# First sequence prepared during the weight loads, fewer clears ahead of attention, attention loops written out

## The edit

The first sequence's `x_ahead` is loaded at the very start; its statistics, normalisation and turns move from the second block into the first. The weight loads are split into those that the first block needs (`first_loaded`) and the rest. The semaphores' starting counts are given by ScalarE instead of SyncE. In the third block the spare rows of `k_stack` are written once, as a 32-bit pattern of two bfloat16 ones; those of `q_stack` are cleared by GpSimd; TensorE's first maxima do not wait for the clears. The loops of the third block are Python loops on all five engines.

```diff
+            first_loads = [
+                (xn[:, 0:KC, :], w_ffn.rearrange("(o p) n -> p o n", p=P)),
+                (b_qk[:], b_attn[0:2 * D].rearrange("(c p) -> p c", p=P)),
+                (w_attn_sb[:], w_attn.rearrange("(k p) n -> p k n", p=P)),
...
                 def _(sp):
+                    sp.dma_start(x_ahead[:], x_view[0]).then_inc(sem["x_ahead_loaded"], 16)
+                    for dst, src in first_loads:
+                        sp.dma_start(dst, src, allow_slow_non_contiguous=True).then_inc(first_loaded, 16)
                     sp.wait_ge(prep, 1)
                     for dst, src in loads:
                         sp.dma_start(dst, src, allow_slow_non_contiguous=True).then_inc(weights_loaded, 16)
-                    for name in STEPS:
-                        sp.sem_inc(sem[name], CREDIT)
...
+                @block.scalar
+                def _(act):
+                    for name in STEPS:
+                        act.sem_inc(sem[name], CREDIT)
+
+                    act.wait_ge(sem["small1"], at("small1", 0, SMALL))
+                    for t in range(NT):
+                        nc.scalar.activation(x_ahead[:, t, :], x_ahead[:, t, :], ACT.Identity,
+                                             bias=small1[:, 0, NT + t:NT + t + 1],
+                                             scale=small1[:, 1, NT + t:NT + t + 1]).then_inc(sem["applied0"], 1)
...
                     done(nc.vector.memset(b_att_h[:], 0.0))
-                    dve.wait_ge(weights_loaded, 16 * len(loads))
-
+                    nc.vector.memset(stats1[:], 1.0).then_inc(stats_made, 1)
+                    dve.wait_ge(stats_made, 1)
+                    dve.wait_ge(sem["x_ahead_loaded"], at("x_ahead_loaded", 0, 16))
+                    for t in range(NT):
+                        nc.vector.bn_stats(stats1[:, NT + t, :], x_ahead[:, t, :]).then_inc(sem["stats0"], 1)
+                    dve.wait_ge(sem["stats0"], at("stats0", 0, NT))
+                    small_chain(dve, 0, "small1", stats1, small1)
+
+                    dve.wait_ge(first_loaded, 16 * len(first_loads))
...
                 def _(pe):
                     pe.wait_ge(consts_made, 2)
+                    for u in range(NU):
+                        pe.wait_ge(sem["applied0"], at("applied0", 0, 2 * u + 2))
...
-                    load_ahead(0)
                     load_x(0)
                     load_ahead(1)
...
                     load_v(0, 0)
+                    sp.wait_ge(q_cleared, 1)
                     rows(0, 0)
                     body(0, 0, tiles=False, ffn=False)
                     body(1, 1, ffn=False)
-                    with sp.Fori(1, n_seq // 2 - 1) as r:
+                    for r in range(1, n_seq // 2 - 1):
                         body(2 * r, 0)
                         body(2 * r + 1, 1)
...
-                    pe.wait_ge(prep_b, N_PREP_B)
                     for k in FIRST_ITEMS:
                         max_item(0, k)
                     max_turn(0, 0)
+                    pe.wait_ge(prep_b, N_PREP_B)
...
-                    with pool.Fori(0, n_seq) as s:
+                    nc.gpsimd.memset(q_stack[STACK:P, :, :], 0.0).then_inc(q_cleared, 1)
+                    for s in range(n_seq):
                         for y in range(NG * NSET):
...
-                    made(nc.vector.memset(q_stack[STACK:P, :, :], 0.0))
-                    made(nc.vector.memset(k_stack[STACK:P, :, :], 0.0))
-                    dve.wait_ge(prep_b, 2)
-                    made(nc.vector.memset(k_stack[STACK:ROWS, :, :], 1.0))
+                    made(nc.vector.memset(k_stack[STACK:P, :, :].bitcast(F32), ONES))
```

More of the change, by code:

```diff
@@ L178, in build_program @@
         weights_loaded = ctx.enter_context(nc.semaphore("weights_loaded"))
+        first_loaded = ctx.enter_context(nc.semaphore("first_loaded"))
         consts_made = ctx.enter_context(nc.semaphore("consts_made"))
@@ L307, in build_program @@
             b_rows = rest[0:B3, 0, 0:2 * D].rearrange("p (b d) -> p b d", b=2)
+            first_loads = [
+                (xn[:, 0:KC, :], w_ffn.rearrange("(o p) n -> p o n", p=P)),
+                (b_qk[:], b_attn[0:2 * D].rearrange("(c p) -> p c", p=P)),
+                (w_attn_sb[:], w_attn.rearrange("(k p) n -> p k n", p=P)),
+                (b_v[:], b_attn[2 * D:3 * D].rearrange("(c p) -> p c", p=P)),
+                (w_proj_sb[:], w_proj.rearrange("(k p) n -> p k n", p=P)),
+                (b_rows[:, 0, :], b_ffn.partition_broadcast(B3)),
+                (b_rows[:, 1, :], b_proj.partition_broadcast(B3)),
+            ]
             loads = [
                 (w_in_sb[:], w_in.rearrange("(k p) n -> p k n", p=P)),
+                (conv_sb[:], conv_w.rearrange("(c p) a t -> p c (a t)", p=P)),
                 (w_x_sb[:, :, 0:2 * DS], w_x.rearrange("(c p) n -> p c n", p=P)),
@@ L314, in build_program @@
                 (w_out_sb[:], w_out.rearrange("(c p) n -> p c n", p=P)),
[L315 to L318, removed]
                 (b_dt_sb[:], b_dt.rearrange("(c p) -> p c", p=P)),
                 (d_sb[:], d_param.rearrange("(c p) -> p c", p=P)),
[L321 to L324, removed]
             ]
@@ L356, in _ @@
                     made(nc.gpsimd.memset(xc_pad[:], 0.0))
+                @block.scalar
[8 more added lines that the diff above has]
+                    for u in range(NU):
+                        act.wait_ge(sem["turned0"], at("turned0", 0, u + 1))
+                        nc.scalar.activation(xt0[:, :, 2 * u * P:2 * (u + 1) * P],
+                                             ps[:, Z_BANK[u % 2], :].rearrange("p (k t) -> p k t", k=KC),
+                                             ACT.Identity).then_inc(sem["feature_major0"], 1)
                 @block.vector
@@ L412, in _ @@
                     pe.wait_ge(consts_made, 2)
+                    for u in range(NU):
+                        pe.wait_ge(sem["applied0"], at("applied0", 0, 2 * u + 2))
+                        if u >= 2:
+                            pe.wait_ge(sem["feature_major0"], at("feature_major0", 0, u - 1))
+                        for k in range(KC):
+                            for a in range(2):
+                                last = nc.tensor.transpose(ps[:, Z_BANK[u % 2], (2 * k + a) * P:(2 * k + a + 1) * P],
+                                                           x_ahead[:, 2 * u + a, k * P:(k + 1) * P], ident[:])
+                        last.then_inc(sem["turned0"], 1)
                     pe.wait_ge(prep, PREP_TURN)
@@ L656, in body @@
                             qk(s - 1, 4, front)
[L658 to L662, removed]
                     body(0, late=False, back=False)
@@ L838, in body @@
                             qk_hi(s - 1, 4)
-                    apply(0, 0, range(NT))
-                    feature_major(0, 0, range(NU))
                     body(0, late=False, back=False)
@@ L1011, in body @@
                             qk_rest(s - 1, 4)
[L1013 to L1016, removed]
                     stats_ahead(1)
@@ L1037, in build_program @@
             prep_b = middle.enter_context(nc.semaphore("prep_b"))
+            q_cleared = middle.enter_context(nc.semaphore("q_cleared"))
             q_stack = msb("q_stack", [P, NH, T], BF16)
@@ L1056, in build_program @@
             m_rows = msb("m_rows", [2 * GH * NT, P], BF16)
-            N_PREP_B = 6
+            N_PREP_B = 4
+            ONES = float(np.array([0x3f803f80], np.uint32).view(np.float32)[0])
             with nc.Block() as block:
@@ L1289, in _ @@
                     max_turn(0, 0)
+                    pe.wait_ge(prep_b, N_PREP_B)
                     body(0, 0, tiles=False, ffn=False)
                     body(1, 1, ffn=False)
-                    with pe.Fori(1, n_seq // 2 - 1) as r:
+                    for r in range(1, n_seq // 2 - 1):
                         body(2 * r, 0)
@@ L1388, in _ @@
                     body(1, 1, ffn=False)
-                    with act.Fori(1, n_seq // 2 - 1) as r:
+                    for r in range(1, n_seq // 2 - 1):
                         body(2 * r, 0)
@@ L1529, in _ @@
                     body(1, 1, ffn=False)
-                    with dve.Fori(1, n_seq // 2 - 1) as r:
+                    for r in range(1, n_seq // 2 - 1):
                         body(2 * r, 0)
```

## The computation

```python
x = x + mamba(layernorm(x))      # W_in, causal convolution, scan over time, gate, W_out
x = x + ffn(layernorm(x))        # 256x256, both operands rounded to 6 bits per block of 32
x = x + attention(layernorm(x))  # 16 heads of 16, causal softmax
x = x + ffn(layernorm(x))
```

## Baseline

| | before |
|---|---|
| median of 3 runs | 3851.21 us |
| profiled execution's own time | 3853.31 us |
| its span | 3851.6 us |
| TensorE busy | 3557.9 us, 92% |
| VectorE busy | 3230.1 us, 84% |
| ScalarE busy | 2381.1 us, 62% |
| GpSimd busy | 340.7 us, 9% |
| mean granted TensorE clock | 0.973 |
| instruction queues | 300 packets, 3.84 MB |

### One profiled run, no edit

The page is one execution under the profiler, slowest core; times in us unless marked ns, Lnnn a source line. Parts: engine busy times, 40 slices in busy tenths (PEclk is TensorE's granted clock), DMA queues, the critical chain, the costliest instruction groups (busy, mean ns, idle before and its releaser), DMA issues.

```text
span 3851.6 us, 72093 instructions
## 1 busy us (share of the span) xinstructions
PE 3557.9 (92%) x21704; PEld 1941.3 (50%) x21960; DVE 3230.1 (84%) x5945; ACT 2381.1 (62%) x4226; POOL 340.7 (9%) x523
## 2 busy tenths in 40 slices
PE   5899999999999997599999999999999999999997
PEld 2555555555555554244455455444544544545544
DVE  4899999999999987788888887887887887888884
ACT  4566666666666663176666666665665666666663
POOL 0000000000000000011111111111111111111110
PEclk9999999999999998699999999999999999999998
DMA  2122222222222212544433343343244333444311
GB/s 79 36 80 77 84 90 85 85 77 80 77 77 98 78 67 92 86 75 77 73 68 62 74 84 55 64 84 70 54 80 73 62 75 67 74 74 80 55 24 44
DMA packets 160076, 278.86 MB, mean 72 GB/s; under 512 B 26912, under 2 KB 77280, under 8 KB 151584
## 3 DMA queue, kind: packets, MB, share of 16 engines
q1 hardware_dynamic: 159776, 275.02, 31.1%
HBM read 172.18 MB, written 101.71 MB: 71 GB/s over the span
## 4 chain that ended last, share of the span: by engine, by line
PE 45%; DVE 9%; issue 4%; ACT 1%; DVEq 0%; POOL 0%; ACTq 0%; DMA 0%; another core or an unknown queue 0%; POOLq 0%; SPq 0%
PE ps L1175 12%; PE ps L1136 11%; PE ps L1158 10%; DVE m_part L1429 5%; PE ps L1219 3%; PE ps L1201 3%; PE ps L1140 2%; PE ps L1184 1%; ACT prob L1340 1%; PE ps L199 1%; DVE xn_c L267 1%; DVE xq_c L262 1%; PE ps L1192 0%; PE ps L1210 0%; DVE k_stack L1520 0%
## 5 line engine op out<-in xcount | busy, mean ns | idle before, releaser
L1340 ACT ACTIVATE prob<-ps 128x512 f32<-128x512 f32 (+1 forms) x2432 | 1269.6, 579 | 745.6 <-PE ps L1158 535.2
L1429 DVE TENSOR_REDUCE m_part<-ps 128x1 f32<-128x512 f32 (+3 forms) x2432 | 1448.8, 655 | 286.1 <-PE ps L1136 140.0
L1136 PE MATMUL ps<-k_stack,q_stack 96*128 96x512 bf16 (+3 forms) x3072 | 858.5, 334 | 91.0 <-DVE ps L1523 42.5
L1158 PE MATMUL ps<-q_stack,k_stack 128*128 128x512 bf16 (+3 forms) x2816 | 734.1, 323 | 7.6 <-ACT prob L1340 2.2
L1413 POOL TENSOR_SCALAR_AFFINE_SELECT prob<-prob 128x512 f32<-128x512 f32 x512 | 333.8, 664 | 3442.8 <-ACT prob L1340 3442.8
L1175 PE MATMUL ps<-prob,v_sb 128*17 128x512 f32 (+3 forms) x6144 | 584.2, 499 | 42.8 <-issue 27.6
L1136 PEld LDWEIGHTS ps<-k_stack,q_stack 96*128 96x128 bf16 x3072 | 290.2, 98 | 406.0 <-DVE m_part L1429 228.6
L484 PE MATMUL ps<-xt,w_in_sb 128*128 128x512 f32 x1024 | 464.2, 600 | 5.2 <-ACT xc_pad L705 3.7
L1158 PEld LDWEIGHTS ps<-q_stack,k_stack 128*128 128x128 bf16 x3072 | 270.0, 98 | 276.8 <-ACT prob L1340 85.9
L1140 PE MATMUL ps<-mask_qk,ident_h 128*128 128x128 bf16 x2048 | 397.1, 222 | 0.0
L1175 PEld LDWEIGHTS ps<-prob,v_sb 128*17 128x17 f32 x6144 | 142.3, 97 | 326.4 <-issue 241.3
(11 more groups left out here) (139 smaller groups left out, 4204.8 us busy)
## 6 DMA issues: line engine op xcount, KB each, us to landing
parts_dram<-part SPq DMA_DIRECT2D x192, 256.0 KB, 2.1
q_stack<-parts_dram SPq DMA_DIRECT2D x384, 128.0 KB, 4.3
k_stack<-parts_dram SPq DMA_DIRECT2D x384, 128.0 KB, 6.4
v_dram<-v_aug SPq DMA_DIRECT2D x16, 1088.0 KB, 4.2
v_sb<-v_dram SPq DMA_DIRECT2D x16, 1088.0 KB, 5.8
x_ahead<-in_L_attn_a_x SPq DMA_DIRECT2D x16, 1024.0 KB, 5.2
x_res<-in_L_attn_a_x SPq DMA_DIRECT2D x16, 1024.0 KB, 7.5
mid_dram<-x_mid SPq DMA_DIRECT2D x16, 1024.0 KB, 5.0
```

Of the source, the lines that this page charges most:

```text
L1136: last = nc.tensor.matmul(out_cols, q_stack[0:STACK, h, qt * P:(qt + 1) * P], k_stack[0:STACK, h, seg * BANK:seg * BANK + w], start=True, ...
L1158: last = nc.tensor.matmul(ps[:, E_BANK[x % 3], m * w:(m + 1) * w], k_stack[:, h, kb * P:(kb + 1) * P], q_stack[:, h, q0:q0 + w], start=Tru ...
L1340: nc.scalar.activation(prob[:, y % PROBS, j * PACK[i]:(j + 1) * PACK[i], 0:w], ps[:, E_BANK[x % 3], 0:PACK[i] * w].rearrange("p (h q) -> p ...
L1429: nc.vector.tensor_reduce(m_part[:, seg, j:j + heads, qt], src, axis=AX.X, op=ALU.max, negate=True).then_inc(sem["max_read"], 1)
```

## On the chip

The edit saved 2.2% of the run time.

The changed kernel takes 3766.39 us (median of 4 runs, 3765.74 to 3767.23) against 3850.36 us for the kernel before on the same chip (4 runs, 3847.52 to 3852.32): ratio 0.9783, 95% interval 0.9766 to 0.98. The profiled execution took 3767.23 us with a span of 3765.4 us. The forecast was 3769 us.

A forecast was written before the change was run, and what follows sets the result against it. Steady work was taken as unchanged, with gains only where TensorE stands still: 15 (start) + 25 (middle) + 37 (jumps) + 5 (crossings inside the loop body) = 82 us; 3851 - 82 = 3769 us, range 3752 to 3790.

The forecast's parts named there:

- Jumps of the loop: Third block's loop: five crossings over backward jumps exceed straight code by some 37 us, nearly all of which should come back.
- The term for the crossings inside a pass of the loop: Crossings inside the third block's loop body, 1 to 3 us longer than straight ones: perhaps 5 us more back.
- TensorE standing still: Whole kernel: steady work stays; the change acts at four places where TensorE stands still, 82 us in sum.
- The strongest way to a slower kernel: Third block: straight stream not fetched in time, twelve bodies each stall 9 us, about 3882 us; slower given 0.03.
- Start: First sequence's load, statistics and turns move into the first block: 17 us back, less about 2, so 15 us.
- The expected delay: Start: second sequence's load comes behind another and its statistics precede VectorE's first convolution, costing about 2 us.
- Opening of the attention block: Third block's start: VectorE's three clearing passes before the first maxima become one of 6.88 us; gain 25 us.
- The step that failed: Third block's start: first stack loads land about when VectorE is free, leaving perhaps 9.5 us with clears and short wait.

## Review

### Why the time fell as forecast, and which terms of the sum were off

The main cause is the loops of the attention block. Written out alone, in the kernel before, they took it from 3852.35 to 3805.09 us, 47.3 us of the 84 us that the whole change brought; put back into the changed kernel they cost 45.5 us (3811.88 against 3766.39 us). At each of the loop's five backward jumps TensorE stood for 4.2 to 4.7 us without a cause in the trace of the kernel before, and ran at a lower granted clock behind it. The other two parts, the earlier first sequence and the shorter opening of the attention block, brought 38.7 us together; no run takes them apart.

- **Direction and total: right.** The forecast was 3769 us, a gain of 82 us; the kernel takes 3766.39 us. But its three terms, for the start, the opening of the attention block and its loops, were 15, 25 and 42 us and measured 18.8, 19.6 and 47.8 us in the marks of the two traces, so the close total owes something to luck: errors of opposite sign.
- **Jumps of the loop, forecast 37 us and 5 more.** The reading was right: from one sequence to the next (a crossing) across a backward jump, the distance between two row loads, the transfers of maxima into `q_stack`, was 6.0 to 9.1 us longer than in straight code, and after the change all crossings are 34.9 us. The five jumps held 37.0 us, as forecast. The term for the crossings inside a pass of the loop, which have no jump, was mis-sized: they were 10.5 us over straight in six (0.9 to 2.9 each) and 1.0 us at the entry, and all of it came back, where 5 us were allowed. These crossings, too, ran at a lower granted clock, 0.91 to 0.95 in the mean against 1.00 afterwards; no term of the forecast named that.
- **Whose jump it was: told too simply.** The forecast spoke of TensorE standing still. With the loop put back into the changed kernel on TensorE alone it took 29.2 us more: TensorE stood 4.1 to 4.9 us at each jump, for no cause that the trace shows, and its granted clock over 10 us at the first was 0.83 instead of 1.00. With the loop put back on VectorE alone it took 21.9 us more, VectorE standing 2.3 to 2.5 us at each jump, and with those of all four engines but TensorE 24.4 us. TensorE's 29.2 and the others' 24.4 us make 53.6, and all loops together 45.5 us, so the stalls hide each other only in small part. VectorE counts here because TensorE's score matmuls for the maxima wait for PSUM banks (the places they write) that VectorE empties: behind the first of these stands TensorE waited 1.05 us before a matmul of the maxima until VectorE's reduction released it. The loops of ScalarE, SyncE and GpSimd were not run alone; with VectorE's they cost some 2.5 us more, within the scatter of the runs.
- **Jumps, not only register waits.** With all loops back the changed kernel took 3811.88 us with two sequences to a pass and 3794.24 us with four, which is three jumps fewer; the crossings that were jumps fell from 41.5 to 44.2 us to 35.6 to 36.9 us. The looped code without a jump keeps about 1 us a crossing. With VectorE's loop alone these crossings keep it (0.8 to 2.3 us), with TensorE's alone they lose it (34.86 us), so VectorE's loop is enough for this part. With it alone, two such crossings at the full clock were still 0.8 to 0.9 us over straight; it was not separated whether that is register waits or something else in VectorE's loop.
- **What a jump waits for.** Three jumps fewer on four engines, at nearly the same number of instructions, meant 25 instruction packets fewer (324 to 299). With TensorE's loop alone an instruction packet lay in each of the five stands, beginning 0.8 to 1.1 us after TensorE's last matmul, where between jumps one came in 14 us; around the first stand three began within 11 us. The Trainium skill says on the page "Runtime: NRT & Kernel Launch", section "Instruction fetch mechanics", that instructions are fetched ahead only in sequence and that a taken branch out of the fetched pages stalls for a fetch. The counts and the times of the packets agree with that. It is not shown that the packet ends the stand: it was over 2.1 to 2.7 us before TensorE went on, and the trace puts the stand down to nothing.
- **The strongest way to a slower kernel, a straight stream that can't be fetched in time: did not happen.** Twelve written-out bodies show 34.9 us at every crossing, and the instruction queues moved 232 packets where the looped kernel moved 300.
- **Start, forecast 15 us, measured 18.8.** The forecast took 17 us back from the 18.8 us between the first sequence's load and the first projection in the old order, and 2 off for a delay behind it. The block of preparations itself became 3.7 us shorter as well, for which the forecast had no term: VectorE began on the weights at 12.41 instead of 17.36 us, as it needs seven loads and not all eighteen. The first projection came 22.3 us earlier. The expected delay was there and larger, 3.5 us: the next sequence's statistics stand before the first convolution, which now follows the projection by 10.7 instead of 7.2 us.
- **Opening of the attention block, forecast 25 us, measured 19.6.** The step that failed is that the first loads of q and k would land at about the time VectorE is free, some 9.5 us from its first clear to the first reduction. The clears were over at 1534.4 us, but a load of `k_stack` landed only at 1537.9 us, and the stretch took 12.5 us (1526.63 to 1539.12). So the first reduction came 14.3 us behind the block's first load (1524.86 to 1539.12) instead of 36.4 us (1543.69 to 1580.12): 22.2 us. Another 2.6 us went back, for which there was no term: the first row load, issued while the DMA engines were still busy, took 4.7 instead of 1.9 us to land.

### What to carry to other kernels

Compare the same distance across a loop's jump and in straight code of the same kernel before costing a loop; the difference includes what the clock loses behind the stall. A jump cost here on TensorE and also on VectorE, for whose results TensorE waits, so writing the loop out on one of the two would have left 22 to 29 us; fewer, longer passes bring their share (17.6 us for three jumps here). And when clears are taken from in front of a block, ask which transfer ends last there next, and whether a small late load now meets it.

### What was not expected of the hardware

A clear's time followed its length per partition and not its partitions: 2 partitions x 16384 bfloat16 took VectorE 13.71 us in the kernel before, and 32 partitions x 8192 words of 32 bits, sixteen times the bytes, 6.88 us. GpSimd took 13.75 us for 32 x 16384 bfloat16. The row of the first, in the timeline of the kernel before:

```profile
1564.35 13.71 DVE L1520 MEMSET k_stack<- 2x16384 bf16 x1 [3.47 <-issue]
```

So writing the pattern as 32-bit words halves the pass.
